# A routed expert stage in which GpSimd issues 32 gathers of token tiles before its first scatter, in place of 18

## The diff under test

One constant changes. In the loop above each scatter now follows a gather that is 31 tiles further on, not 17. All gathers and scatters are still issued once, with the same waits.

```diff
@@ -38,7 +38,7 @@
 DEPTH = 4
 AHEAD = 7
 WP = FF + NC + E
-LAG = 17
+LAG = RING - 1
 QUARTER = 4
 HS = G // 2
 SC = 16
```

## The computation

```python
def _L0_ffn_ref(x, router_w, W1, b1, W2, b2):
    T = Lx * Bx                                   # 8192 tokens
    tokens = x.reshape(T, D)                      # D = 128
    final_e = _route(tokens, router_w)            # one of 8 experts per token
    out = jnp.zeros_like(tokens)
    for e in range(E):
        h = jax.nn.relu(tokens @ W1[e] + b1[e])   # 128 -> 512
        y = h @ W2[e] + b2[e]                     # 512 -> 128
        out = out + jnp.where((final_e == e)[:, None], y, 0.0)
...
x = x + _L0_xattn_ref(_layernorm(x, axis=-1), ctx_768, ...)
x = x + _L0_ffn_ref(_layernorm(x, axis=-1), ...)
```

## Where the time went without the edit

| | before |
|---|---|
| time, median of 3 runs | 553.0 us (550.98 to 557.37) |
| the profiled execution | 551.12 us, span 549.3 us |
| mean granted TensorE clock | 0.912 |
| busy: TensorE, VectorE, ScalarE, GpSimd | 70%, 69%, 65%, 36% |
| expert stage, first gather to end of span | 372.9 to 549.3 us |

### Its profile

The page is one execution under the profiler, slowest core; times in us unless marked ns, Lnnn a source line. Parts: engine busy times, 40 slices in busy tenths (PEclk is TensorE's granted clock), DMA queues, the critical chain, the costliest instruction groups (busy, mean ns, idle before and its releaser), DMA issues.

```text
span 549.3 us, 10418 instructions
## 1 busy us (share of the span) xinstructions
PE 385.4 (70%) x2861; PEld 306.3 (56%) x2861; DVE 377.2 (69%) x941; ACT 355.8 (65%) x827; POOL 198.3 (36%) x276
## 2 busy tenths in 40 slices
PE   0370427999999789768784232154999988898994
PEld 0230015699989633335552222053999877787894
DVE  2999997578888779949998887893454443343452
ACT  1589987678888469769973541052877656566572
POOL 7300192253535200000000000006667777777764
PEclk9999999999999989978997555576999999999998
DMA  9920000000000000000339900005656555555550
GB/s 214 251 62 1 1 0 0 2 1 2 0 0 0 1 1 1 0 0 2 79 79 252 236 12 1 0 1 191 211 210 219 199 175 179 174 190 185 187 196 30
DMA packets 45137, 48.67 MB, mean 89 GB/s; under 512 B 10232, under 2 KB 32800, under 8 KB 45088
## 3 DMA queue, kind: packets, MB, share of 16 engines
q1 hardware_dynamic: 39728, 38.59, 23.4%
q0 software_dynamic: 4096, 8.46, 5.8%
q10 hardware_dynamic: 1264, 1.03, 0.7%
HBM read 16.20 MB, written 8.45 MB: 45 GB/s over the span
## 4 chain that ended last, share of the span: by engine, by line
PE 30%; DVE 24%; ACT 15%; issue 14%; POOL 13%; DMA 3%; SPq 0%; POOLq 0%; DVEq 0%; ACTq 0%
POOL out L594 9%; PE psum L956 6%; PE psum L972 5%; DVE big L1546 4%; POOL xall L587 4%; PE psum L1138 3%; ACT xqT L759 2%; PE psum L964 2%; PE psum L1147 2%; ACT tok_b L759 2%; DMA keys<-in_ctx 2%; ACT big L662 2%; DVE xqT L1628 2%; DVE part L1322 2%; ACT big L619 1%
## 5 line engine op out<-in xcount | busy, mean ns | idle before, releaser
L587 POOL DMA_INDIRECT xall<-token_rows,src_of x64 | 62.0, 968 | 201.2 <-DVE slot_of L1675 182.0
L828 ACT ACTIVATE xqT<-psum,feat 128x128 f32<-128x128 f32 x284 | 81.0, 368 | 39.2 <-PE psum L1138 38.2
L1147 PE MATMUL psum<-keys,xqT 128*128 x568 | 78.3, 281 | 1.5 <-issue 1.1
L1138 PE MATMUL psum<-xqT,feat 128*128 128x128 f32 x568 | 77.1, 280 | 0.0
L594 POOL DMA_INDIRECT out<-xall,src_of x64 | 63.2, 987 | 27.6 <-issue 16.8
L1147 PEld LDWEIGHTS psum<-keys,xqT 128*128 128x128 f32 x568 | 68.8, 192 | 5.6 <-issue 4.6
L1138 PEld LDWEIGHTS psum<-xqT,feat 128*128 128x128 f32 x568 | 70.8, 196 | 0.0
L1697 DVE TENSOR_SCALAR xqT<-xall 128x128 f32 x71 | 26.0, 366 | 41.2 <-DMA xall<-token_rows,src_of 39.7
L1703 DVE TENSOR_TENSOR xqT<-psum,feat 128x128 f32<-128x128 f32 x71 | 20.7, 292 | 44.2 <-PE psum L1147 35.4
L561 POOL TENSOR_TENSOR qb<-qb,arec 128x308 f32<-128x308 f32 x32 | 21.8, 699 | 64.6 <-DVE arec L1380 64.6
L972 PE MATMUL psum<-probT,keys 78*128 78x128 f32 x256 | 34.8, 282 | 1.8 <-ACT probT L724 1.8
(11 more groups left out here) (301 smaller groups left out, 927.9 us busy)
## 6 DMA issues: line engine op xcount, KB each, us to landing
feat<-keys SPq DMA_DIRECT2D x71, 322.0 KB
token_rows<-xall SPq DMA_DIRECT2D x4, 1040.0 KB, 8.0
xall<-in_x SPq DMA_DIRECT2D x8, 512.0 KB, 7.1
keys<-in_L_ffn_W SPq DMA_DIRECT2D x1, 2048.0 KB, 13.1
keys<-in_L_ffn_W SPq DMA_DIRECT2D x8, 256.0 KB, 6.6
keys<-in_ctx SPq DMA_DIRECT2D x4, 462.0 KB, 6.8
xall<-token_rows,src_of POOLq DMA_INDIRECT x64
out<-xall,src_of POOLq DMA_INDIRECT x64, 2.6
```

The costliest lines, as they stand in the source:

```text
L587: pool.indirect_dma_start(xring[:, t % RING, :], None, rows, bass.IndirectOffsetOnAxis(ap=src_of[:, t:t + 1], axis=0)).then_inc(s_g[t % TU ...
L828: m = act.activation(hT[a % DEPTH][:, P * c:P * c + P], bank(2 + a % 2)[:, P * c:P * c + P], ACT.Relu, bias=w_now[a % AHEAD][:, FF + c:FF ...
L1138: m = pe.matmul(bank(2 + a % 2)[:, P * c:P * c + P], w_now[a % AHEAD][:, P * c:P * c + P], gT[a % DEPTH], start=True, stop=True)
L1147: m = pe.matmul(bank(4 + a % 2, E), hT[a % DEPTH][:, P * c:P * c + P], w2s[:, bass.ds(e, 1), c, :].rearrange("p e d -> p (e d)"), start=(c ...
```

## Expected

GpSimd's issues and waits were taken to bound the expert stage. Gains of 4.84 (first wait), 3.32 (last eight steps) and 0.64 us (runs), together 8.8, off the 553.0 median gave 544.2 us, range 541.5 to 548.6.

## On the chip

Change in run time: -1.5%.

The changed kernel takes 544.83 us, the median of 4 runs (544.57 to 545.4), against 552.5 us (550.98 to 557.37, 4 runs) of the kernel before: a ratio of 0.9853, 95% interval 0.9823 to 0.9882. It was timed again beside other kernels on two occasions: 545.36 against 552.97 us (0.9844, interval 0.9795 to 0.9894) and 545.07 against 554.91 us (0.9835, 0.9811 to 0.986). The change is worth 1.5 to 1.7%; the medians differ by 7.7, 7.6 and 9.8 us, and most of that spread is in the kernel before. The prediction was 544.2 us, within 541.5 to 548.6.

What follows compares the result with a forecast made beforehand.

Steps and rivals of the forecast that it cites:

- What bounds the kernel: Expert stage: GpSimd's 128 gather and scatter issues, one after the other, plus its two waits set the length.
- Step 1, the front: Ahead of scatter 0: 14 moved gathers fill the 5.14 us wait, 4.84 us less idle; scatter 0 at 413.09.
- Step 2, the moved gathers' own waits: Gathers 18 to 31: their waits for earlier gathers and VectorE's tiles cost nothing; longest landing taken as 5.0 us.
- the one new wait: ScalarE's overwriting of a ring slot might wait for the scatter 32 tiles back; covered by some 8 us.
- Steps 3 and 4, pairs and the last run: After scatter 0: 32 pairs of 2.574 us, then 31 scatters of 1.279; last scatter at 535.11, not 543.91.
- Step 4, "which stay": Behind the last scatter: landing and end of program, 5.39 us, were to stay unchanged, making the span 540.5 us.
- Is the compute early enough: VectorE's results: result 70 starts at 519.7, or 523.6 with late tiles, before the last scatter needs it at 535.1.
- The parts of the sum: GpSimd's stage: 4.84 us from the first wait, 3.32 from the last eight steps, 0.64 from runs; together 8.8.
- Rival A: End of the stage: compute ends late, the end wait stays, only 5.5 us gained, about 547.5; chance 0.10.
- Rival B: GpSimd's issues: VectorE holds them back, 0.25 us a pair, 8.0 over 32 pairs, about 552; chance 0.05.
- Rival C: TensorE falls to its lower clock in the dense stretch, slower than before, about 569 with 25 such passes; chance 0.02.
- Rival D: GpSimd isn't the bound and its issue steps only follow the data; no change, 553 us; chance 0.03.

Runs made afterwards that it cites:

- LAG = 22: The changed kernel with a lead of 22 tiles in place of 31: 544.74 us, against 545.07 for the change and 554.91 before.
- two separate edits: In the changed kernel, only the front wait filled: 548.25 us against 552.97 before; only the end changed, front wait left: 550.4 against 554.19.
- LAG = 19: The changed kernel with a lead of 19 tiles in place of 31: 547.89 us, against 545.36 for the change and 552.97 before.

## Afterwards

### Why the prediction was right, step by step

**What bounds the kernel.** Right, and shown: the stage stays as long as GpSimd's issues are when the passes end 11 us later (LAG = 22), and it becomes 13.7 us shorter when issues are taken away.

**Step 1, the front.** Scatter 0 was to come 413.09 - 372.92 = 40.17 us after the first gather; it came at 414.65 - 374.38 = 40.27.

**Step 2, the moved gathers' own waits.** None cost anything: no idle time above 0.31 us between the 32 gathers. The 5.0 us taken as the longest landing was exceeded, by gather 5, which VectorE took 5.66 us after the start of its issue; a moved gather waits for one that is 10.0 us back, so the cover held. Nor did the one new wait appear that the prediction looked for: ScalarE never stood idle ahead of its copy into `yring`.

**Steps 3 and 4, pairs and the last run.** The last scatter was forecast 162.19 us after the first gather, it was 162.34. The three step lengths held to 0.4%, and their errors partly cancel: 1.251 us for a gather in a run (1.249 forecast), 2.580 for a pair (2.574) and 1.275 for a scatter in a run (1.279).

**Step 4, "which stay".** This term was wrong. The 5.39 us behind the last scatter became 6.58 in this profile, 6.53 and 6.58 in two more: 1.2 us that the sum lacks. The stage of the profiled execution also began 1.46 us later than in the one before, for code that is the same. So its span fell by 8.65 - 1.19 - 1.46 = 6.0 us, 549.3 to 543.3, where 8.8 was forecast. The median fell by 7.7 us (8.65 - 1.2 = 7.5 is the sum with the tail corrected). That the median came within 0.6 us of the forecast is in part luck, for the median before is 552.5 to 554.9 us on the four occasions, and on one of them the change was worth 9.8 us. The 3.32 us for the end wait is likewise the size in one execution, in which the last gather was taken after 2.83 us and the time was 551.12, near the lowest of all runs before. With the landings of 4.4 to 4.6 us of two other kernels that wait would be, by estimate, 1.6 to 1.7 us longer. No second trace of the kernel before was kept to show how much of its spread this is.

**Is the compute early enough.** Yes. Forecast for result 70 were 146.8 us after the first gather (519.7 - 372.92), or up to 150.7 if the last tiles come late; it was 148.12, 147.30 and 146.81. A pass took 1.919 us, not the 2.07 that was kept as a bound. Tile 63 was taken 4.89 us after its issue, within the 5.0 allowed, and VectorE waited 2.0 us for it, where up to 3.9 was reckoned with. The waits for gathers fell to 11.1 us, under the 15 given.

**The parts of the sum.** 4.84 for the front and 3.32 for the end were sizes of waits, and it is right that both go. As gains of two separate edits they are not additive to the tenth: alone they gave 3.6 and 3.45 us of stage (the second with the 0.64 for the runs). With the end wait left in place, the landing of the last gather, 2.8 or 4.4 us, still reaches the end; where no scatter waits for results, it is hidden.

**Rival A** (the passes end late) did not happen; it does at LAG = 19, where four waits at the end remain. **Rival B** (VectorE holds GpSimd back): from 415 to 480 a gather took 973 ns and a scatter 996, against 977 and 988 before in the same stretch, with VectorE busy for 34.1 of the 65 us instead of 26.9 and the DMA engines for a share of 0.65 instead of 0.55. By groups of this stretch, first before, then after:

```profile
L587 POOL DMA_INDIRECT xall<-token_rows,src_of x26 | 25.4, 977 | 7.9 <-issue 7.9
L594 POOL DMA_INDIRECT out<-xall,src_of x25 | 24.7, 988 | 7.6 <-issue 7.6
```

```profile
L594 POOL DMA_INDIRECT out<-xall,src_of x26 | 25.9, 996 | 7.9 <-issue 6.4 <-DVE xall L1709 1.5
L587 POOL DMA_INDIRECT xall<-token_rows,src_of x25 | 24.3, 973 | 7.6 <-issue 5.5 <-DVE xqT L1697 2.1
```

8 ns more for one, 4 less for the other; B had the price at 125 ns for each (0.25 us a pair). The rule of the Trainium skill that was set against the change ("SBUF — State Buffer", section "SBUF: two separate sides") has VectorE stop GpSimd's writing of descriptors while it runs an instruction in a two-port mode; with these VectorE instructions, at this load, the traces show no stall of that size. They don't tell which of VectorE's modes these instructions ran in. **Rival C**: the granted clock was 1.00 in every stretch of 20 us from 396 to 516, the higher of its two levels. **Rival D** (GpSimd isn't the bound) fell, as the last scatter moved by 8.65 us.

### What to carry to other kernels

Where an engine only issues, count its steps: number times step length, plus its waits, is a bound that an average busy share (36% here) hides, and a longer lead pays just until the last wait of that engine is gone; here 22 did what 31 does. A wait's size is what can be gained only if all later waits on the same chain go too. The chain of work that ended last may name another engine when two are level; move that engine's end and see whether the time follows.

### What the runs showed of the hardware that was not expected

An indirect DMA costs GpSimd nearly the same time with 64 rows as with 128: half the rows save 0.05 of 0.97 us. The Trainium skill gives about 1 us to the first byte of a DMA that GpSimd issues and puts it down to making it ("DMA: Bandwidth & Descriptors", section "Latency and other measured facts"), and the mean of 0.96 us a gather and 0.98 a scatter, with 0.30 us to the next, agrees. By this a cheaper stage needs fewer of them, not smaller ones; the passes would allow some 15 us less (147.3 against 162.3).

The time from the last scatter's start to the end of the program is not a constant: 5.4 to 6.6 us over the kernels that write everything, with the order of GpSimd's DMAs alone different, and 10.7 in the one with half its scatters. The clock does not explain it, and of what else changes with it no run singles out the cause.

The kernels in which GpSimd never waits also repeat better. In six sets of runs (four to six runs each) with a lead of 22 to 31 every time lay between 543.55 and 546.12 us, while the kernel before gave 550.65 to 557.37 in four sets. That the varying landings of gathers, which reach the end only where a wait is left, make this difference is likely from the above, but was not tested.
